# Decay row in a language-model kernel: its last column copied by GpSimd, and the input weights' low halves moved from VectorE to GpSimd

### What does this kernel compute?

```python
h = _L0_tok_ref(x, W, delta_values, token_indices)          # embedding, 2048 x 512
h = h + attn(_layernorm(h), ...)                            # the mixer
h = h + ffn(_layernorm(h), ...)

# the mixer
proj = rms(x, norm_w) @ in_proj_w.T
z, xc, B, C, dt = split(proj)
xc = silu(conv_b + sum(conv_w[k] * xp[k:k + s] for k in range(4)))   # causal, 4 taps
dt = softplus(dt + dt_bias); A = -exp(A_log)
def step(h, (x_t, B_t, C_t, dt_t)):
    h = exp(A * dt_t) * h + B_t * x_t
    y_t = einsum(h, C_t) + D * x_t
y = rms(y, inner_norm_w) * silu(z)
out = x + y @ out_proj_w.T
```

### What was edited?

GpSimd copies the last column of `e_row` (as a product with a column of ones) to a new double-buffered `e_end`, and `h_dec` reads that copy. `c_dec` waits for the copy instead of for the load, and the next load of `e_row` waits for `c_dec` alone. The copy stands in GpSimd's order behind `y_acc` and ahead of `g_lo`. The low halves of the input weights in the groups' slots 8 to 11 are taken by GpSimd, after `h_dec`; those of the first group and of the output weights stay on VectorE. The semaphore of the low halves is split in two, with the counts and the waits adjusted to it.

```diff
--- before.py
+++ after.py
@@ -527,6 +527,7 @@
         m_t = sb("m_t", [P, 2, GH, P])
         e_last = sb("e_last", [P, 2, GH])
         e_row = sb("e_row", [P, GH, P])
+        e_end = sb("e_end", [P, 2, GH])
         cum_row = sb("cum_row", [P, GH, P])
         cum_col = sb("cum_col", [P, SLOTS, GH])
         c_dec = sb("c_dec", [P, GH, P])
@@ -557,7 +558,7 @@
         cum_in, e_in = sem("cum_in"), sem("e_in")
         col_in = [sem(f"col_in{i}") for i in range(2)]
         h_in = sem("h_in")
-        w_hi_done, w_lo_done = sem("w_hi"), sem("w_lo")
+        w_hi_done, wo_lo_done, wi_lo_done = sem("w_hi"), sem("wo_lo"), sem("wi_lo")
         par_done = sem("par")
         tables_done = sem("tables")
         proj_done = sem("proj")
@@ -566,7 +567,7 @@
         xth_done, zth_done = sem("xth"), sem("zth")
         x_done, z_done = sem("x"), sem("z")
         xt_done, xtok_done = sem("xt"), sem("xtok")
-        relu_done, e_done = sem("relu"), sem("e")
+        relu_done, e_done, eend_done = sem("relu"), sem("e"), sem("eend")
         m_done, cdec_done, elast_done = sem("m"), sem("cdec"), sem("elast")
         y_mm, y_done = sem("y_mm"), sem("y")
         xdec_done, s_done, hdec_done, h_done = sem("xdec"), sem("s"), sem("hdec"), sem("h")
@@ -617,22 +618,26 @@
 
 
                 if n < 2:
-                    wait(sp, piece_done, 4, g, 0)
-                    wait(sp, w_lo_done, 6, g, 4)
+                    if isinstance(g, int) and g == 0:
+                        sp.wait_ge(wi_lo_done, 4)
+                    else:
+                        wait(sp, piece_done, 4, g, 0)
                 elif n < 4:
                     wait(sp, piece_done, 4, g, n - 1)
                 else:
-                    wait(sp, w_lo_done, 6, g, 4 + n - 1)
+                    wait(sp, wi_lo_done, 4, g, 4 + n - 3)
                 sp.dma_start(stage[:, n % 2, :], src).then_inc(raw_in[n % 2], 16)
 
             def load_piece(g, i):
 
+                src = d["w_ffn"][g, :, i * PIECE:(i + 1) * PIECE]
                 if i >= 2 and not exists(g, SLOTS):
                     wait(sp, piece_done, 4, g, i - 1)
+                elif i < 2:
+                    wait(sp, wo_lo_done, 2, g, i + 1)
                 else:
-                    wait(sp, w_lo_done, 6, g, 4 + i + 1 + (2 if i >= 2 else 0))
-                sp.dma_start(stage[:, i % 2, 0:PIECE], d["w_ffn"][g, :, i * PIECE:(i + 1) * PIECE]
-                             ).then_inc(raw_in[i % 2], 16)
+                    wait(sp, wi_lo_done, 4, g, 4 + i + 1)
+                sp.dma_start(stage[:, i % 2, 0:PIECE], src).then_inc(raw_in[i % 2], 16)
 
             def store_piece(g, i):
                 wait(sp, piece_done, 4, g, i + 1)
@@ -658,10 +663,7 @@
             def load_e(g, s):
 
                 of = d["ecum"][g + s // SLOTS, s % SLOTS].partition_broadcast(P)
-                if (s - 1) % CHUNKS < CHUNKS - 1:
-                    wait(sp, hdec_done, 12, g, state_count((s - 1) // CHUNKS, (s - 1) % CHUNKS))
-                else:
-                    wait(sp, cdec_done, 16, g, s)
+                wait(sp, cdec_done, 16, g, s)
                 sp.dma_start(e_row[:, :, :].rearrange("p h c -> p (h c)"), of).then_inc(e_in, 16)
 
             def body(g, s):
@@ -669,7 +671,7 @@
                     load_params(0)
                     for n in range(2, 6):
                         if n >= 4:
-                            wait(sp, w_lo_done, 6, 0, n - 3)
+                            wait(sp, wi_lo_done, 4, 0, n - 3)
                         sp.dma_start(stage[:, n % 2, :], d["w_in"][0, n - 2]).then_inc(raw_in[n % 2], 16)
                     sp.dma_start(h_first[:, :, :], d["h_first"][0]).then_inc(h_in, 16)
                     load_cum_columns(0, 0)
@@ -733,7 +735,7 @@
                     i, j, is_x = kind(s)
                     b = i % BATCH
                     if i % BATCH == 0:
-                        wait(pe, w_lo_done, 6, g, (6 if i else 0) + j + 1)
+                        wait(pe, wi_lo_done, 4, g, (4 if i else 0) + j + 1)
 
                     if is_x:
                         wait(pe, z_done, 8, g, x_count(i - 1, j))
@@ -792,7 +794,7 @@
                               x_dec[:, :, :].rearrange("p h c -> p (h c)"), start=True, stop=True
                               ).then_inc(s_done, 1)
                 if s == 2:
-                    split_products(p_o[:, :], (y_hi, w_lo, (w_lo_done, 6, g, 6)), begun=True).then_inc(o_done, 1)
+                    split_products(p_o[:, :], (y_hi, w_lo, (wo_lo_done, 2, g, 2)), begun=True).then_inc(o_done, 1)
             groups(pe, body)
 
         @block.scalar
@@ -896,17 +898,12 @@
 
         @block.vector
         def _(dve):
-            def weight_lo(g, n):
+            def output_weight_lo(g, n):
 
                 wait(dve, w_hi_done, 6, g, 4 + n + 1)
-                if n < 2:
-                    dve.scalar_tensor_tensor(out=wo_lo[:, n, :], in0=stage[:, n % 2, :],
-                                             scalar=half[:, 6 * n + 5:6 * n + 6], in1=wo_hi[:, n, :],
-                                             op0=ALU.mult, op1=ALU.subtract).then_inc(w_lo_done, 1)
-                else:
-                    dve.tensor_tensor(wi_lo[:, n - 2, :, :].rearrange("p c m -> p (c m)"), stage[:, n % 2, :],
-                                      wi_hi[:, n - 2, :, :].rearrange("p c m -> p (c m)"), ALU.subtract
-                                      ).then_inc(w_lo_done, 1)
+                dve.scalar_tensor_tensor(out=wo_lo[:, n, :], in0=stage[:, n % 2, :],
+                                         scalar=half[:, 6 * n + 5:6 * n + 6], in1=wo_hi[:, n, :],
+                                         op0=ALU.mult, op1=ALU.subtract).then_inc(wo_lo_done, 1)
 
             def parameters(g):
 
@@ -945,8 +942,11 @@
                 if s == -4:
                     parameters(0)
                     tables(0)
-                    for n in range(2, 6):
-                        weight_lo(-1, n)
+                    for n in range(4):
+                        dve.wait_ge(w_hi_done, n + 1)
+                        dve.tensor_tensor(wi_lo[:, n, :, :].rearrange("p c m -> p (c m)"), stage[:, n % 2, :],
+                                          wi_hi[:, n, :, :].rearrange("p c m -> p (c m)"), ALU.subtract
+                                          ).then_inc(wi_lo_done, 1)
                 if exists(g, s - 1):
                     wait(dve, y_done, 16, g, s)
                     wait(dve, glo_done, 16, g, s - 1)
@@ -990,15 +990,13 @@
                     dve.tensor_tensor(m_now, m_now,
                                       k["cb"][:, (s + 1) % SLOTS, :].unsqueeze(1).to_broadcast([P, GH, P]), ALU.mult
                                       ).then_inc(m_done, 1)
-                if 8 <= s < 12 and exists(g, SLOTS):
-                    weight_lo(g, s - 6)
                 if s in PIECE_SLOTS:
                     round_piece(g, PIECE_SLOTS.index(s))
                 i, q = s // CHUNKS, s % CHUNKS
                 if exists(g, s - 2) and s != 2:
                     add_output(g, s)
                 if s == 1:
-                    weight_lo(g, 0)
+                    output_weight_lo(g, 0)
                 if exists(g, s):
                     wait(dve, y_mm, 16, g, s + 1)
                     wait(dve, x_done, 8, g, x_count(i, GT - 1))
@@ -1012,7 +1010,7 @@
                     ins.then_inc(y_done, 1)
                 if s >= -1 and exists(g, s + 1):
                     at = slice(((s + 1) % SLOTS) * P, ((s + 1) % SLOTS + 1) * P)
-                    wait(dve, e_in, 16, g, s + 2, 16)
+                    wait(dve, eend_done, 16, g, s + 2)
                     wait(dve, y_mm, 16, g, s + 1)
                     dve.tensor_tensor(c_dec[:, :, :], e_row[:, :, :],
                                       k["c_t"][:, at].unsqueeze(1).to_broadcast([P, GH, P]), ALU.mult
@@ -1025,7 +1023,7 @@
                                           p_s[:, 0:GC].rearrange("p (h c) -> p h c", h=GH), ALU.add
                                           ).then_inc(h_done, 1)
                 if s == 1:
-                    weight_lo(g, 1)
+                    output_weight_lo(g, 1)
                 if s == 2:
                     add_output(g, s)
                 if s == 15 and exists(g, SLOTS):
@@ -1049,6 +1047,11 @@
                         pool.tensor_tensor(k["y_acc"][:, at], k["y_acc"][:, at],
                                            sq[:, j, :, :].rearrange("p n t -> p (n t)"), ALU.add
                                            ).then_inc(sqa_done, 1)
+                if s >= -1 and exists(g, s + 1):
+                    wait(pool, e_in, 16, g, s + 2, 16)
+                    wait(pool, hdec_done, 12, g, state_count((s - 1) // CHUNKS, (s - 1) % CHUNKS))
+                    pool.tensor_tensor(e_end[:, (s + 1) % 2, :].unsqueeze(2), e_row[:, :, P - 1:P],
+                                       k["one_col"][:, :].unsqueeze(1).to_broadcast([P, GH, 1]), ALU.mult).then_inc(eend_done, 1)
```

(13 more changed lines are left out.)

### What does the profiler show before the change?

The page is one execution under the profiler, slowest core; times in us unless marked ns, Lnnn a source line. Parts: engine busy times, 40 slices in busy tenths (PEclk is TensorE's granted clock), DMA queues, the critical chain, the costliest instruction groups (busy, mean ns, idle before and its releaser), DMA issues. The chain is left out here.

```text
span 1627.0 us, 33111 instructions
## 1 busy us (share of the span) xinstructions
PE 1449.0 (89%) x8683; PEld 1049.3 (64%) x8706; DVE 1322.6 (81%) x2761; ACT 1178.8 (72%) x2889; POOL 550.7 (34%) x631
## 2 busy tenths in 40 slices
PE   3567999999999999999999999999999995389997
PEld 1245777776777777777777777777777774144443
DVE  5933698897988978888888888888888885788886
ACT  3642778787778787787887878878778872278886
POOL 5330233333333333333333323333333332145442
PEclk9998999999999999999999999999999997699999
DMA  8612233333333433333343343433434434400000
GB/s 297 224 52 72 98 118 122 123 121 114 111 117 122 121 112 121 116 123 118 117 122 111 120 125 106 128 113 120 123 108 130 123 90 152 190 8 21 26 19 33
DMA packets 103423, 182.62 MB, mean 112 GB/s; under 512 B 18112, under 2 KB 27712, under 8 KB 101504
## 3 DMA queue, kind: packets, MB, share of 16 engines
q1 hardware_dynamic: 102000, 177.06, 34.5%
q0 software_dynamic: 1280, 4.20, 0.8%
HBM read 165.35 MB, written 15.86 MB: 111 GB/s over the span
## 5 line engine op out<-in xcount | busy, mean ns | idle before, releaser
L835 ACT ACTIVATE m_t<-cum_row,cum_col 128x128 f32<-128x128 f32 x768 | 244.2, 391 | 39.5 <-issue 24.9
L727 PE MATMUL p_proj<-x_hi,wi_hi 128*128 128x512 f32 x768 | 238.4, 432 | 27.3 <-DVE conv L977 19.0
L1055 POOL TENSOR_TENSOR g_lo<-gate,g_hi 128x256 fp32r<-128x256 f32 x192 | 148.5, 773 | 224.7 <-issue 175.9
L973 DVE SCALAR_TENSOR_TENSOR conv<-p_proj,half,conv 128x511 f32<-128x511 f32 (+2 forms) x288 | 214.6, 745 | 6.8
L727 PE MATMUL p_proj<-x_lo,wi_hi 128*128 128x512 f32 x768 | 212.8, 399 | 0.0
L727 PE MATMUL p_proj<-x_hi,wi_lo 128*128 128x512 f32 x768 | 211.2, 397 | 0.0
L1049 POOL TENSOR_TENSOR y_acc<-y_acc,sq 128x256 f32<-128x256 f32 x192 | 142.6, 743 | 149.5 <-ACT sq L860 142.0
L727 PEld LDWEIGHTS p_proj<-x_hi,wi_hi 128*128 128x128 f32 x768 | 138.6, 190 | 69.4 <-DVE conv L977 34.1
L1017 DVE TENSOR_TENSOR c_dec<-e_row,c_t 128x512 f32<-128x512 f32 x192 | 137.0, 713 | 52.3 <-DMA e_row<-ecum_scratch 52.0
L1071 POOL TENSOR_TENSOR h_dec<-h_next,e_row 128x256 f32<-128x256 f32 x96 | 86.4, 901 | 257.7 <-DVE h_next L1024 257.7
L727 PEld LDWEIGHTS p_proj<-x_hi,wi_lo 128*128 128x128 f32 x768 | 145.6, 190 | 35.8
(11 more groups left out here) (182 smaller groups left out, 2901.4 us busy)
## 6 DMA issues: line engine op xcount, KB each, us to landing
cum_row<-cum_scratch SPq DMA_DIRECT2D x192, 256.0 KB, 3.2
e_row<-ecum_scratch SPq DMA_DIRECT2D x192, 256.0 KB, 3.4
w_raw<-in_w_ffn SPq DMA_DIRECT2D x12, 1024.0 KB, 8.1
stage<-in_w_in SPq DMA_DIRECT2D x48, 256.0 KB, 3.5
stage<-in_w_ffn SPq DMA_DIRECT2D x48, 256.0 KB, 3.9
stage<-in_w_out SPq DMA_DIRECT2D x24, 256.0 KB, 3.1
tern_scratch<-piece SPq DMA_DIRECT2D x48, 128.0 KB, 1.8
tern<-tern_scratch SPq DMA_DIRECT2D x12, 512.0 KB, 5.8
```

Source lines behind the costliest of these rows:

```text
L727: last = pe.matmul(out, w[c], x[c], start=(p == 0 and c == 0 and not begun), stop=(p == len(passes) - 1 and c == len(w) - 1 and not more))
L835: ins = act.activation(m_t[:, (s + 1) % 2, h, :], cum_row[:, h, :], ACT.Relu, scale=-1.0, bias=cum_col[:, at, h:h + 1])
L973: dve.scalar_tensor_tensor(out=cv[:, back:], in0=p_proj[j % 2][:, 0:SEQ - back], scalar=half[:, 6 * j + tap:6 * j + tap + 1], in1=cv[:, ba ...
L1055: pool.tensor_tensor(g_lo[:, (s - 1) % 2, :, :], gate[:, :, :], g_hi[:, (s - 1) % 2, :, :], ALU.subtract).then_inc(glo_done, 1)
```

### How long did it take before?

| | before |
|---|---|
| time, median of 3 runs | 1629.43 us (1629.01 to 1630.01) |
| the profiled execution: its own time, its span | 1628.78 us, 1627.0 us |
| PE busy | 1449.0 us, 89% |
| DVE busy | 1322.6 us, 81% |
| ACT busy | 1178.8 us, 72% |
| POOL busy | 550.7 us, 34% |
| of the 400 us from 400 to 800 us: PE, DVE, ACT, POOL busy | 385.37, 344.25, 314.75, 134.66 us |
| DVE c_dec (L1017), 192 times | 137.0 us, mean 713 ns, 52.3 us idle before |
| POOL h_dec (L1071), next states, 96 times | 86.4 us, mean 901 ns |
| POOL subtraction or product of 128x512 elsewhere (L1344), 64 times | 95.7 us, mean 1505 ns |
| SyncE's waits from 200 to 1350 us: cum_row load (L649) for the decay matrix | 597.5 us, 185 times |
| the same: e_row load (L665) for h_dec | 148.1 us, 113 times |

### Did it help?

Change in run time: +0.63%.

The changed kernel takes 1639.70 us (median of 4 runs, 1637.79 to 1641.70) against 1629.56 us before (also the median of 4): 10.1 us slower, ratio 1.0063 with a 95% interval of 1.0045 to 1.0080. That lies just outside the predicted range, on the side opposite to the forecast. The profiled execution took 1641.70 us, its span is 1638.4 us.

A forecast was written before the change was run, and what follows sets the result against it. The prediction took TensorE as the bound in the steady stretch. From 1629.4 us it subtracted 6 us for the low halves and added 4 us for the column copy, giving about 1627 us, range 1615 to 1638.

The forecast's parts named there:

- the side opposite to the forecast: Whole kernel: forecast somewhat faster, 1627 us from 1629.4; chances faster 0.42, within 0.2% 0.28, slower 0.30.
- TensorE is the bound and VectorE's lateness reaches it through the convolution: Steady stretch: TensorE busy 385.37 of 400 us; relieving VectorE returns at most 17.2 us of projections' waits for the convolution.
- The low halves are worth 6 us, by one stall of 0.55 us in a group: Input weights' low halves off VectorE: one TensorE stall, 0.55 us at 737.66, times 11 groups, saves about 6 us.
- GpSimd takes about twice VectorE's time for the subtraction, and its results are wanted only slots later: Low halves' subtraction on GpSimd: about twice as long, estimated from 1505 ns for that size; results wanted only slots later.
- The row's earlier release buys little, as its load stands behind the cumulative row's: Decay row's load: at decayed C's 0.90 us wait the cumulative row's load held it up, so earlier release buys little.
- The copy costs 0.3 us of VectorE's time in 55 waits, 16 us, and a quarter of it, 4 us, reaches TensorE: Column copy between row and decayed C: 0.3 us with handover, 55 waits, about 16 us on VectorE, 4 us reaching TensorE.
- The guess of a quarter: Share of the copy's roughly 16 us of VectorE time that reaches TensorE: perhaps a quarter, 4 us.
- The named way to slower: `g_lo` is pushed past the gate's need, about 1640 us: Copy ahead of g_lo delays it past the gate's need; slots at a batch's first chunk lose some 0.2 us, about 1640 us.

### Why was the prediction wrong?

The main cause is the place of the column copy in GpSimd's order. The copy must wait for the decay row's load, and standing ahead of `g_lo`, the subtraction for the gate's low half, it made `g_lo` wait for that load as well, so that `g_lo` runs just when VectorE has its decayed C to do, and `h_dec` beside the gate. Moving the copy behind `g_lo`, and nothing else, took the kernel from 1639.7 to 1626.1 us, from 10.1 us slower than before to 4.1 us faster. That the rest of the change isn't to blame is shown by its parts: the copy with its waits alone made the kernel 20.2 us slower (1650.3 us), the low halves alone 11.9 us faster (1618.2 us).

How the late `g_lo` turns into VectorE's time is seen in the durations of decayed C, the product `c_dec` on VectorE: 713 ns in the mean before, 956 ns after. Of the 192 in the changed kernel, 96 start while `g_lo` runs on GpSimd and take 1.13 us in the mean, and 80 start while GpSimd runs nothing and take 0.68 us. In the kernel before, 21 started beside `g_lo`. So 36.7 of the 46.6 us that decayed C grew by stand beside `g_lo`; another 9.1 us stand beside the weight subtractions that GpSimd took over, 11 times with 1.52 us each. The gate grew too, from 422 to 556 ns, mostly beside `h_dec`. The accumulation `acc`, which reads one operand from the products' banks and not from SBUF, took 679 ns before and 677 ns after, and 676 ns in the 79 cases that started beside a GpSimd instruction.

The Trainium skill's page "SBUF — State Buffer", section "Who interferes with whom", says that a VectorE instruction with two SBUF inputs contends with a GpSimd instruction that reads SBUF, and that the order of issue decides which of them blocks. The trace agrees on both counts: in the changed kernel GpSimd was first and `c_dec` took 1.20 us; with decayed C waiting for the load itself, VectorE was first, `c_dec` took 0.69 us and the copy 0.62 us instead of 0.20.

Point by point:

- **TensorE is the bound and VectorE's lateness reaches it through the convolution.** Right in the main: a group took 99.68 us of TensorE's time before and 100.51 us after. But TensorE's wait for the convolution before a projection, the one that the prediction counted, stayed the same over the steady stretch, 17.2 us before and 17.4 us after, since one slot was relieved and others came later. The new waits are 5.3 us before the transpose of the finished convolution, and 1.9 us more in a wait for ScalarE's `x_dec` at a group's start (15.1 to 17.0 us), whose cause stays open.
- **The low halves are worth 6 us, by one stall of 0.55 us in a group.** Right in sign, half the size: 11.9 us measured alone. The stall was gone, but relief on VectorE also shortened slots in which TensorE had shown no wait, as slot 11, from 6.17 to 5.94 us. A group shrank by 0.89 us, while TensorE's idle time in it fell by 0.54 us (3.34 to 2.80). Here, counting only the idle time in front of TensorE's instructions undercounted what a late VectorE costs.
- **GpSimd takes about twice VectorE's time for the subtraction, and its results are wanted only slots later.** Right: 1406 ns against 752 ns with the low halves alone, and the kernel gained. The Trainium skill's "GPSIMD Engine Reference", section "3.1 Elementwise — side-by-side cycle accounting", gives a ratio of 1.96 for an fp32 addition of 2048 elements; the trace has 1.87 for this subtraction of 512, near it.
- **The row's earlier release buys little, as its load stands behind the cumulative row's.** Not refuted, not settled. In the changed kernel the load still stood 0.59 us behind that load at the group's start. With the copy behind `g_lo` and decayed C waiting for the load itself, the kernel took 1613.1 us, some 5 us less than with the low halves alone (1618.2 us), and the two intervals overlap.
- **The copy costs 0.3 us of VectorE's time in 55 waits, 16 us, and a quarter of it, 4 us, reaches TensorE.** This step failed. The copy with its waits, without the moved low halves, cost 20.2 us. The hand-over itself was well taken: a copy of 0.20 us, and `c_dec` starts 0.23 us after the copy does. What was mis-sized is VectorE's time: in that run decayed C and the gate were busy 50.4 us longer than before and the idle time before decayed C grew by 12.6 us, 63 us together in place of 16 (29.4 us of idle time that had stood before the gate was used up meanwhile, so not all of it is lateness). The term left out `g_lo`, which the copy's wait delays until it runs beside decayed C, and whose order alone is worth 14 us. The guess of a quarter was not the fault: 20.2 of 63 us is about a third.
- **The named way to slower: `g_lo` is pushed past the gate's need, about 1640 us.** Half of this happened. `g_lo` was pushed late and the kernel took 1639.7 us, but the gate never waited for it: VectorE had no idle time before the gate at all. The delay was paid in the durations of decayed C and the gate. Only with decayed C waiting for the load itself, and the copy still ahead of `g_lo`, did the gate wait for `g_lo`, 25.5 us. That the number came out to 0.3 us is in part luck. The step should have been in the sum and not in the warning: the diff shows an in-order engine made to wait for a load ahead of work that doesn't need it, and the prediction's own rows held a decayed C of 1.13 us, which ran beside `g_lo`, where 0.69 us was usual.

The two errors had opposite signs: the copy cost 16 us more than forecast and the low halves gave 6 us more, which is why the forecast of 1627 us missed by 13 us only.

Taking away the hand-over alone brought nothing. With decayed C waiting for the load itself and the copy still ahead of `g_lo`, the copy ran beside decayed C, `g_lo` came behind it, the gate waited, and the kernel took 1643.1 us. All four kernels below have the low halves on GpSimd:

| | decayed C waits for the copy | decayed C waits for the load |
|---|---|---|
| copy ahead of `g_lo` | 1639.7 us | 1643.1 us |
| copy behind `g_lo` | 1626.1 us | 1613.1 us |

### What carries over to other kernels?

When an instruction with a new wait is put into an in-order engine's stream, price what stands behind it as well: look at when those instructions could start before, and what the other engines do at the new time. Moving work off a loaded engine can pay more than the stalls that are seen with it (11.9 us here, for a stall of 0.55 us in each group, some 6 us in all), so its gain can hide the loss of another part of the same change: time the parts apart. A tiny operation put between a load and its reader costs more than its own time: the reader also waits for what stands ahead of it on the other engine. Here that was 13 us for 192 copies of 0.20 us.

### What did the runs show of the hardware?

Of two instructions that overlap on VectorE and GpSimd and both read their operands from SBUF, the later one takes longer, by most of what the first one still had to run: `c_dec` 1.20 us beside a `g_lo` of 0.74 us that began 0.08 us earlier, against 0.68 us in the 80 cases of that kernel with GpSimd idle at its start. The earlier one keeps its time: with the copy behind `g_lo`, 36 decayed Cs beside an `h_dec` that began later took 0.69 us, and those `h_dec` 1.05 us instead of 0.62. The small size of the later one doesn't shield it: the copy of four elements a partition took 0.62 us beside a `c_dec` that had begun 0.13 us before, and 0.20 us alone. `acc`, with one operand from the products' banks, was not stretched: 676 ns beside GpSimd, 678 ns otherwise.
